# Beta accumulated onto the rows of x, eight x buffers, and the first variances moved in a GNN node stage

**Trace summary.** The page is one execution under the profiler, slowest core; times in us unless marked ns, Lnnn a source line. Parts: engine busy times, 40 slices in busy tenths (PEclk is TensorE's granted clock), DMA queues, the critical chain, the costliest instruction groups (busy, mean ns, idle before and its releaser), DMA issues. The chain is left out here.

```text
span 2528.1 us, 48435 instructions
## 1 busy us (share of the span) xinstructions
PE 2136.1 (84%) x13972; PEld 1822.5 (72%) x13972; DVE 1910.7 (76%) x5083; ACT 1419.2 (56%) x3398; POOL 1493.8 (59%) x1048
## 2 busy tenths in 40 slices
PE   4567679999999999999675888888888888888883
PEld 2244458998999999898564777777777777777773
DVE  5987765565566556565332999999999999999997
ACT  1044433333333333333211788888888888888887
POOL 1022244777777777777542666666666666666665
PEclk9999989999999999999887999999999999999997
DMA  8999999777777777777667999999999999999994
GB/s 324 393 393 395 395 391 321 139 144 135 139 142 142 137 139 141 140 136 138 120 100 222 290 319 315 322 307 324 310 324 309 322 314 318 318 312 324 309 324 124
DMA packets 210725, 645.53 MB, mean 255 GB/s; under 512 B 19760, under 2 KB 72242, under 8 KB 198190
## 3 DMA queue, kind: packets, MB, share of 16 engines
q1 hardware_dynamic: 149570, 465.43, 47.3%
q0 software_dynamic: 61120, 179.69, 39.5%
HBM read 310.86 MB, written 282.80 MB: 235 GB/s over the span
## 5 line engine op out<-in xcount | busy, mean ns | idle before, releaser
L404 POOL DMA_INDIRECT xe<-in_x_dram,gidx x392 | 392.4, 1001 | 165.4 <-issue 140.1
L1060 POOL TENSOR_TENSOR new<-x_in,cand 128x1024 f32<-128x1024 f32 x98 | 231.7, 2364 | 351.2 <-ACT cand L1101 351.2
L416 POOL DMA_INDIRECT sums<-total,sidx x196 | 313.4, 1599 | 159.6 <-DMA sums<-total,sidx 66.7
L518 ACT ACTIVATE sig<-hid_ps 128x512 f32<-128x512 f32 x98 | 58.6, 598 | 548.5 <-PE hid_ps L680 548.5
L1183 PE MATMUL nrz_ps<-hh_lo,nxt_hi 128*128 128x512 f32 x784 | 310.8, 396 | 0.0
L1183 PE MATMUL nrz_ps<-hh_hi,nxt_lo 128*128 128x512 f32 x784 | 310.6, 396 | 0.0
L1183 PE MATMUL nrz_ps<-hh_hi,nxt_hi 128*128 128x512 f32 x784 | 310.0, 395 | 0.0
L873 DVE SCALAR_TENSOR_TENSOR hid<-hid_ps,inv,sig 128x256 f32<-128x256 f32 x196 | 85.8, 479 | 218.7 <-ACT sig L518 218.7
L1224 DVE TENSOR_TENSOR rz<-nrz_ps,g_in 128x1024 f32<-128x1024 f32 x196 | 238.1, 1215 | 7.1 <-PE h_ps L1184 7.1
L1064 POOL TENSOR_TENSOR new<-new,rz 128x1024 f32<-128x1024 f32 x98 | 236.9, 2417 | 7.7
L1110 ACT ACTIVATE squares<-new,less 128x256 f32<-128x256 f32 x392 | 194.9, 499 | 69.1 <-DVE less L1243 69.1
(11 more groups left out here) (176 smaller groups left out, 6978.5 us busy)
## 6 DMA issues: line engine op xcount, KB each, us to landing
sums<-fill SPq DMA_DIRECT2D x131, 1152.0 KB, 5.8
g_in<-sums SPq DMA_DIRECT2D x97, 1536.0 KB, 8.9
x_beta<-beta_b SPq DMA_DIRECT2D x98, 512.0 KB, 5.4
x_in<-in_x_dram SPq DMA_DIRECT2D x97, 512.0 KB, 5.9
x_beta<-in_x_dram POOLq DMA_DIRECT2D x97, 512.0 KB, 5.9
out_dram<-result SPq DMA_DIRECT2D x97, 512.0 KB, 3.0
xe<-in_x_dram,gidx POOLq DMA_INDIRECT x392, 3.7
sums<-total,sidx POOLq DMA_INDIRECT x196, 6.0
```

The lines of the kernel that those rows point to most:

```text
L404: pool.indirect_dma_start(out=xe[:, t.slot4, j, :], out_offset=None, in_=x[:, :], in_offset=bass.IndirectOffsetOnAxis(ap=gidx[:, t.slot4, ...
L416: pool.indirect_dma_start(out=sums[:, :], in_=total[:, t.total_slot, tile, :], in_offset=None, out_offset=bass.IndirectOffsetOnAxis(ap=sid ...
L1060: pool.tensor_tensor(new[:, t.slot], x_in[:, t.slot4], cand[:, t.slot], ALU.subtract).then_inc(diff_set, 1)
```

**Starting point.**

| | before |
|---|---|
| median of 3 runs | 2528.03 us (2526.09 to 2528.79) |
| the profiled execution, its time | 2529.93 us |
| its span in the profile | 2528.1 us |
| mean granted TensorE clock, share of full | 0.968 |
| busy share of the span: PE, DVE, ACT, POOL | 84%, 76%, 56%, 59% |
| from 1700 to 1900 us (node stage), of 200 us: PE, DVE, ACT, POOL | 176.44, 191.21, 173.36, 126.71 us |
| DMA share and rate in that stretch | 0.97, 316 GB/s |
| two successive shifts (L1276) on DVE | start at 1804.12 and 1815.72 us |

**Task.**

```python
gi = agg @ w_ih.T + b_ih                    # [N, 3D]
gh = x @ w_hh.T + b_hh                      # [N, 3D]
r = sigmoid(i_r + h_r)
z = sigmoid(i_z + h_z)
n = tanh(i_n + r * h_n)
x_new = (1.0 - z) * n + z * x
mu, var = mean(x_new, -1), var(x_new, -1)
y = gamma * (x_new - mu) / sqrt(var + 1e-05) + beta
x = layernorm(x + y)                        # output, [N, D] float32
```

**Patch.**

`x_in` gets eight buffers. The transfers that lay beta are gone, and so is `x_beta`. A constant tile `beta4`, filled once by ScalarE, is added onto x in its own buffer by GpSimd's accumulating transfer, issued once the difference that reads x is taken (it still stands behind the roots); a semaphore increment of GpSimd's own goes ahead of it. The residual reads `x_in`. A load of x waits for the residual seven blocks back instead of the difference three blocks back. On VectorE `variances` moves ahead of `reset(t, 1)`. The loop body holds eight turns. The diff, cut to its core:

```diff
@@ -938,14 +946,14 @@
         def sem(name):
             return ctx.enter_context(nc.semaphore(name))
 
-        x_in = sb("x_in", [P, 4, ROWS, D], F32)
+        x_in = sb("x_in", [P, 8, ROWS, D], F32)
         g_in = sb("g_in", [P, 4, ROWS, G3], F32)
         xt_hi = sb("nxt_hi", [P, 2, KD, BLOCK], F32R)
         xt_lo = sb("nxt_lo", [P, 2, KD, BLOCK], F32R)
         rz = sb("rz", [P, 2, ROWS, RZ], F32)
         cand = sb("cand", [P, 2, ROWS, D], F32)
         new = sb("new", [P, 2, ROWS, D], F32)
-        x_beta = sb("x_beta", [P, 4, ROWS, D], F32)
+        beta4 = sb("beta4", [P, ROWS, D], F32)
         resid = sb("resid", [P, 4, ROWS, D], F32)
         result = sb("result", [P, 2, ROWS, D], F32)
         squares = sb("squares", [P, 2, ROWS, D], F32)
@@ -968,10 +976,12 @@
         h_ps = [psum("h_ps0", [P, 2, D]), psum("h_ps1", [P, 2, D])]
         gamma_ps = rows_ps[:, 0]
 
-        x_landed = [sem(f"x_landed{s}") for s in range(4)]
+        x_landed = [sem(f"x_landed{s}") for s in range(8)]
+        beta_set = sem("beta_set")
         g_landed = [sem(f"g_landed{s}") for s in range(4)]
         stored = [sem("stored0"), sem("stored1")]
         half_set = sem("half_set")
+        pool_passed = sem("node_pool_passed")
         spread_clear = sem("spread_clear")
         rows_kept = sem("rows_kept")
         x_turned = sem("x_turned")
@@ -985,8 +995,7 @@
         cand_set = sem("cand_set")
         diff_set = sem("diff_set")
         zdiff_set = sem("zdiff_set")
-        beta_laid = [sem(f"beta_laid{s}") for s in range(4)]
-        x_added = [sem(f"x_added{s}") for s in range(4)]
+        beta_added = [sem(f"beta_added{s}") for s in range(4)]
         new_set = sem("new_set")
         less1_set = sem("less1_set")
         scaled_set = sem("scaled_set")
@@ -1006,16 +1015,16 @@
             return peeled is None or 0 <= peeled - behind < blocks
 
         def steps(engine, step):
-            turns(engine, step, 6, blocks - 4, blocks + 4, UNROLL)
+            turns(engine, step, 6, blocks - 4, blocks + 4, 8)
 
         block = ctx.enter_context(nc.Block())
 
         @block.sync
         def _(sp):
             def load(t, parts):
-                if not t.below(4):
-                    sp.wait_ge(diff_set, t.n - 3)
-                sp.dma_start(x_in[0:parts, t.slot4], rows_of(x, t.n, parts)).then_inc(x_landed[t.slot4], 16)
+                if not t.below(8):
+                    sp.wait_ge(resid_set, t.n - 7)
+                sp.dma_start(x_in[0:parts, t.slot8], rows_of(x, t.n, parts)).then_inc(x_landed[t.slot8], 16)
                 if not t.below(4):
                     sp.wait_ge(pre_set, t.n - 3)
                 sp.dma_start(g_in[0:parts, t.slot4], rows_of(sums, t.n, parts)).then_inc(g_landed[t.slot4], 16)
@@ -1023,25 +1032,15 @@
             def store(t, parts):
                 sp.wait_ge(result_set, t.n + 1)
                 sp.dma_start(rows_of(out, t.n, parts), result[0:parts, t.slot]).then_inc(stored[t.slot], 16)
-
-            def lay_beta(t):
-                if not t.below(4):
-                    sp.wait_ge(resid_set, t.n - 3)
-                sp.dma_start(x_beta[:, t.slot4], beta_b[:].unsqueeze(1).to_broadcast([P, ROWS, D])
-                             ).then_inc(beta_laid[t.slot4], 16)
 
             def step(t, peeled):
                 if peeled == 0:
                     load(t, P)
                     load(t.at(1), P)
-                    lay_beta(t)
-                    lay_beta(t.at(1))
                 if live(peeled, -2):
                     load(t.at(2), last_parts if peeled == blocks - 3 else P)
                 if live(peeled, 4):
                     store(t.at(-4), last_parts if peeled == blocks + 3 else P)
-                if live(peeled, -2):
-                    lay_beta(t.at(2))
 
             steps(sp, step)
             sp.wait_ge(stored[0], 16 * ((blocks + 1) // 2))
@@ -1057,32 +1056,34 @@
                 if not t.below(2):
                     pool.wait_ge(squared1_set, t.n - 1)
                     pool.wait_ge(scaled_set, t.n - 1)
-                pool.tensor_tensor(new[:, t.slot], x_in[:, t.slot4], cand[:, t.slot], ALU.subtract).then_inc(diff_set, 1)
+                pool.tensor_tensor(new[:, t.slot], x_in[:, t.slot8], cand[:, t.slot], ALU.subtract).then_inc(diff_set, 1)
 
             def gate_difference(t):
                 pool.wait_ge(diff_set, t.n + 1)
                 pool.tensor_tensor(new[:, t.slot], new[:, t.slot], rz[:, t.slot, :, D:], ALU.mult).then_inc(zdiff_set, 1)
 
-            def add_x(t, parts):
-
-                pool.wait_ge(beta_laid[t.slot4], 16 * (t.use4 + 1))
-                pool.dma_start(x_beta[0:parts, t.slot4], rows_of(x, t.n, parts), accum_op=ALU.add
-                               ).then_inc(x_added[t.slot4], 16)
+            gate = Gate(pool, pool_passed)
+
+            def add_beta(t):
+
+                pool.wait_ge(diff_set, t.n + 1)
+                gate.take_waits()
+                pool.dma_start(x_in[:, t.slot8], beta4[:], accum_op=ALU.add).then_inc(beta_added[t.slot4], 16)
 
             def root(t):
                 pool.wait_ge(var_set, t.n - 1)
                 pool.tensor_tensor(rstd[:, t.slot], var_eps[:, t.slot], minus_half[:], ALU.pow).then_inc(rstd_set, 1)
 
             def step(t, peeled):
-                if peeled == 0:
-                    add_x(t, P)
+                if peeled == 1:
+                    pool.wait_ge(beta_set, 1)
                 if live(peeled, 1):
                     difference(t.at(-1))
                     gate_difference(t.at(-1))
                 if peeled is None or 2 <= peeled < blocks + 3:
                     root(t)
-                if live(peeled, -1):
-                    add_x(t.at(1), last_parts if peeled == blocks - 2 else P)
+                if live(peeled, 1):
+                    add_beta(t.at(-1))
 
             steps(pool, step)
 
@@ -1132,6 +1133,7 @@
                 if peeled == 0:
                     high_x(t, 0)
                     high_x(t, 1)
+                    act.copy(beta4[:], beta_b[:].unsqueeze(1).to_broadcast([P, ROWS, D])).then_inc(beta_set, 1)
                 if live(peeled, -1):
                     high_x(t.at(1), 0)
                 if live(peeled, 1):
@@ -1159,13 +1161,13 @@
         def _(pe):
             def turn_x(t, h):
                 if h == 0:
-                    pe.wait_ge(x_landed[t.slot4], 16 * (t.use4 + 1))
+                    pe.wait_ge(x_landed[t.slot8], 16 * (t.use8 + 1))
                 if h or not t.below(1):
                     pe.wait_ge(xt_lo_set, 2 * t.n + h)
                 for jj in range(2):
                     for k in range(KD):
                         ins = pe.transpose(turn_ps[:, k, jj * P:(jj + 1) * P],
-                                           x_in[:, t.slot4, 2 * h + jj, k * P:(k + 1) * P], ident[:])
+                                           x_in[:, t.slot8, 2 * h + jj, k * P:(k + 1) * P], ident[:])
                 ins.then_inc(x_turned, 1)
 
             def products(t, h):
@@ -1256,10 +1258,10 @@
 
             def residual(t):
                 dve.wait_ge(scaled_set, t.n + 1)
-                dve.wait_ge(x_added[t.slot4], 16 * (t.use4 + 1))
+                dve.wait_ge(beta_added[t.slot4], 16 * (t.use4 + 1))
                 for j in range(ROWS):
                     ins = dve.scalar_tensor_tensor(out=resid[:, t.slot4, j], in0=resid[:, t.slot4, j],
-                                                   scalar=rstd[:, t.slot, 0, j:j + 1], in1=x_beta[:, t.slot4, j],
+                                                   scalar=rstd[:, t.slot, 0, j:j + 1], in1=x_in[:, t.slot8, j],
                                                    op0=ALU.mult, op1=ALU.add, accum_out=sum2[:, t.slot, j:j + 1])
                 ins.then_inc(resid_set, 1)
                 dve.wait_ge(resid_set, t.n + 1)
@@ -1291,12 +1293,12 @@
                     add_sums(t, 1)
                 if live(peeled, 2):
                     scale(t.at(-2), 1, ROWS)
+                if peeled is None or 2 <= peeled < blocks + 3:
+                    variances(t, peeled)
                 if live(peeled, 0):
                     reset(t, 1)
                 if live(peeled, -1):
                     low_x(t.at(1), 1)
-                if peeled is None or 2 <= peeled < blocks + 3:
-                    variances(t, peeled)
 
                 if live(peeled, 1):
                     update(t.at(-1))
```

More of the change, by code:

```diff
@@ L80, in use2, with slot8 @@
     @property
+    def slot8(self):
+        return self.c % 8
+    @property
     def use2(self):
@@ L86, in use4, with use8 @@
         return self.unroll // 4 * self.i + self.c // 4
+    @property
+    def use8(self):
+        return self.unroll // 8 * self.i + self.c // 8
 def turns(engine, step, first, last, end, unroll=2):
```

**After the run.** The edit cost 3.2% of the run time.

| | before | after |
|---|---|---|
| median of five runs | 2528.03 us | 2610.68 us (2608.65 to 2611.04) |
| ratio after to before, 95% interval | | 1.0325 (1.0311 to 1.0339) |
| the profiled execution's span | 2528.1 us | 2608.8 us |
| from 1700 to 1900 us: DVE busy | 191.21 us | 182.79 us |
| in that stretch: DMA share, rate | 0.97, 316 GB/s | 0.80, 249 GB/s |

The kernel became 82.7 us slower, and VectorE, which sets the pace, became less busy. A turn is measured from one shift to the next. The extra time falls apart in two: 10 branches times (17.65 - 11.87) is 58 us, and 0.28 us in each of some 90 turns is 25 us.

The account below looks back on a forecast made before the run. VectorE was taken to set the pace in the node stage, busy 191 of 200 us. 2528 less 27 for the shift's wait is 2501, taken as 2502 us since roots may end slightly late; range 2492 to 2516.

Parts of the forecast that it names:

- The earlier loads of x cost nothing on VectorE.: Node stage: issuing the loads of x earlier than before was claimed to add 0 us to VectorE's time.
- They will be set at about 1801.1, so the roots can start some 0.1 us behind the product: Node stage: variances set before GpSimd's second difference product ends; roots start near 1801.85, end near 1803.6, before VectorE asks.
- VectorE's own work stays the same: Node stage: only the 0.29 us wait before the shift goes; VectorE's own instruction time was claimed unchanged.
- That is 27 to 28 us: VectorE's wait before the shift for GpSimd's roots, 0.29 us a block, wholly gone over 93 to 98 blocks.
- The transfer of beta neutral, 5 us to spare: GpSimd's accumulating transfer: lands 5.9 us after issue, issued about 11 us before the residual needs it; about 5 us spare.
- The forecast's way to the other side: Accumulating transfer lands over 12 us after issue; each microsecond beyond delays every block's residual, one gives about 2595 us; slower 0.07.

**Why the prediction was wrong.**

The forecast was 2502 us, faster by about 27. The time came out at 2610.7, slower by 83. The main cause is a line of the change that the forecast passed over, the loop body of eight turns.

- *What was left out: eight turns in the loop body.* The forecast did not mention it and gave it no time. With this alone, put on VectorE only, the old kernel took 2573.0 us against 2528.4. At each of 10 branches back VectorE stands still for about 5 us (branch at 1921.7, next instruction at 1927.2), and in each of these gaps one 8 KB packet of VectorE's instruction queue starts, 1.8 us ahead of the next instruction. With four turns that queue is silent for the whole of this stage, and VectorE goes on in 0.3 us. VectorE, busy 191 of 200 us before the change, has almost no slack, so most of a gap shows in the time: 4.3 us a branch. In the kernel after, the gaps are 6.9 to 7.5 us and the distance across a branch is 17.65 us for 11.87: 58 of the 83 us, the early loads of the next point included. The Trainium skill, Runtime: NRT & Kernel Launch, section Instruction fetch mechanics, states that a taken branch whose target is outside the two-page window fetches the page before execution goes on; the gap and the packet in it agree with that. It also gives TensorE a four times larger instruction memory than VectorE's. TensorE, with 472 matmuls in a body where VectorE has 250 instructions, goes on in 0.2 us here.

- *"The earlier loads of x cost nothing on VectorE."* False, once there are such gaps. The loads of x and of the sums, 2 MB, were issued 1.7 and 1.1 us ahead of the branch in the kernel after with only the variances put back, and the gap was 6.5 us; held back until they fell right behind it (at 0.1 and 0.7 us), the gap was 4.6 us, and the kernel was 39.5 us slower than before in place of 61.5. So the early loads cost some 22 us: 17.5 at the 10 branches (17.18 to 15.43 us each), the rest mostly in turns where the sum onto x came late. In the mean, the instruction packet of the gap started 2.8 us behind the branch with late loads, 4.5 us with early ones, and 5.5 us in the kernel after, and the next instruction ran 1.8 us behind it each time. So it is the start of this packet that early loads put off. That it stands behind the loads' packets in the DMA engines is the likely reason; when it was asked for is not in the trace. Why it starts another microsecond later in the kernel after stays open; there GpSimd's transfer is issued 2.9 us ahead of the branch, and 2.0 to 2.4 us with the variances back.

- *"They will be set at about 1801.1, so the roots can start some 0.1 us behind the product"* (the variances moved ahead). The second half held: the roots do start 0.11 us behind the product, and the wait of 0.29 us before the shift is gone. The first half failed. The variances' instruction now begins under GpSimd's product and does not end before it, 0.86 us in place of 0.16, and VectorE's next instruction starts that much later. With it "VectorE's own work stays the same" failed too. This costs more than the wait gave: moved alone, 2559.1 us against 2528.4. Written as scalar_tensor_tensor with one input in PSUM, at the same place and with the same waits, it takes 0.16 us and the kernel 2484.4 us. So the form of the instruction is what collides, and not a wait for its data; operation and input were changed together, and which of them matters was not separated. The Trainium skill, SBUF — State Buffer, section Who interferes with whom, says that VectorE in a 2-port performance mode, which `tensor_scalar` can enter, and GpSimd block each other for the whole of an instruction, and that a VectorE instruction with at most one SBUF input outside those modes does not contend; the run agrees in both halves.

- *"That is 27 to 28 us" for the wait.* It was undersized. The run without the collision gained 0.46 us a turn and 44.0 us in all. The 0.29 us that the profile shows as idle is measured from the end of the record in front. But VectorE's records overlap: without the wait the shift starts 0.08 us after the means start, with it 0.46 us after. That is 0.38 us in this turn and 0.41 in the next. The rest up to 0.46 was not taken apart.

- *The transfer of beta neutral, 5 us to spare.* Half right. It costs nothing that shows by itself with the loads late (landing in 5.3 us, ratio 1.0159 against 1.0176 for the body alone, intervals overlapping). With the early loads and the variances back at their old place it landed in 9.9 to 12.3 us, and the residual waited for it 10 times in 900 us, 3.1 us in all. In the kernel after, where GpSimd issues it earlier, it landed in 7.8 us (median), and no wait of the residual for it shows. The forecast's way to the other side, a landing over 12 us, hardly happened and is not the cause.

Together, each step on top of the one before: the body of eight turns with the transfer of beta and the eight buffers costs 39.5 us while the loads are late, the early loads add 22, and the moved variances add 21. That makes the 83. The moved variances alone cost 31, and inside the change 10 less. The traces of both show why. Away from the branches a turn became 0.30 us longer by the move alone (11.59 to 11.89), but only 0.19 longer inside the change (11.68 to 11.87), mostly because the move also ended the late landings of the sum onto x, which had made those turns 11.68 us in place of 11.6. In the 10 turns across a branch the variances take 0.16 us, for GpSimd's product ends during VectorE's gap; these turns became 0.47 us longer all the same (17.18 to 17.65), as the gap grew by 1.0 us.

**What to carry to other kernels.**

When a change needs more buffers and so a longer loop body, look for the pair of branch and next instruction on each engine's sequencer, and for instruction packets; an engine without slack pays nearly all of each reload. Before moving a small VectorE instruction forward, look at what GpSimd runs at the new place: if it is a long operation, try the small one in the form in which it ran here without loss, scalar_tensor_tensor with one operand read from PSUM. And a load that is issued earlier than it is needed is not free when something urgent, here the loop's own code, is fetched at that moment.

**What the runs showed of the hardware.**

A `tensor_scalar` on 128x8 numbers in on-chip memory took 0.85 to 1.06 us beside a GpSimd `tensor_tensor` in the kernel with the move alone (80 turns) and 0.16 us away from it. It ended within 0.04 us of GpSimd's operation, with no idle time and no releaser in the profile; a duration that grows with no change of shape is the sign to look for. The time of the collision shows as busy, so VectorE's busy time is too high by it.

A loop body of 250 instructions on VectorE was loaded again in each pass, and one of 125 was not (both counted between two branches, without the sequencer's own). The reload came as some five packets of 8 KB, one of them in the gap at the branch. The gap was 4.2 to 7.5 us in the runs here. Where it was followed packet by packet, the packet started 2.8 to 5.7 us behind the branch, depending on what else the DMA engines carried, and the next instruction ran 1.8 to 1.9 us behind the packet.

TensorE's granted clock was 1.00 (2.4 GHz) from 1800 to 2100 us in the kernel before and 0.91 in the mean in the kernel after, where TensorE stands idle some 6 us in front of its first transposes behind each of VectorE's gaps (in one, until 1940.41). Behind that gap, from 1940 to 1944 us, it was 0.50 (1.2 GHz). The first 128x512 matmuls there are recorded with 0.63 us, and with 0.40 us ahead of the gap. What this alone costs was not isolated. Between 1500 and 2400 us VectorE's waits for TensorE come to 3.3 us, in five turns, and to none in the kernel before, so it is a small part.
